# Contexts and latents turned by VectorE instead of TensorE, with the first scores moved ahead and up products in three passes

## What was changed

- The contexts of group 1 are loaded a second time in blocks (into `y`, free until then), and VectorE turns them; `make_q` of group 1 permutes its channels to match. TensorE's transposes of these contexts go.
- The latents of groups 1 to 3 are written to DRAM, read back in blocks, and turned by VectorE; ScalarE issues these transfers in groups 1 and 2, SyncE in group 3. TensorE's transposes of them go. The latent products of groups 1 to 3 are placed earlier, in other banks.
- In the front, the scores of batch 0 stand ahead of the transposes of batch 1's context, and the copies on ScalarE and VectorE follow that order.
- The up products of group 0 run in three passes over the channels, so that `hT_lo` and `up_lo` are waited for later.
- gamma and beta are loaded later, behind the down weights; GpSimd issues the transfer for `fc1` between the halves of up3; ScalarE's loop over groups is unrolled.

```diff
+        ctx_blocks_second = y[:].rearrange("p b (c w) -> p b c w", c=BLOCKS)
...
         def latent_bank(g, b):
-            return (ctx_bank, tok_bank)[b] if is_last(g) else lat_bank
+            return lat_bank if is_first(g) else (tok_bank, latT_bank)[b]
...   SyncE
+            def last_lat_blocks(b):
+                g = GROUPS - 1
+                sp.wait_ge(scaled_ready, nth(g, b))
+                sp.dma_start(lat_scratch[b], lat[:, b, :]).then_inc(lat_written[b], 16)
+                sp.wait_ge(lat_written[b], 16 * g)
+                sp.wait_ge(lat_turned, nth(g, b) - 2 * PAIR)
+                for a in range(BLOCKS):
+                    sp.dma_start(lat_blocks[quarter(a), b, :, :], blocks_of(lat_scratch[b])[a]
+                                 ).then_inc(lat_blocks_loaded[b], 16)
...
             load_piece("down0")
+            for b in range(PAIR):
+                load_ctx_blocks(1, b)
+            for j in range(1, UPS):
+                load_piece(f"down{j}")
+            for b in range(PAIR):
+                load_x(2, b)
+            sp.wait_ge(lo_ready["fc1"], lo_done("fc1"))
             for t, src in ((gamma, ln_gamma), (beta, ln_beta)):
...
-            for j in range(1, UPS):
-                load_piece(f"down{j}")
-            for b in range(PAIR):
-                load_x(2, b)
...   TensorE
+            def up_by_parts(j, c):
+                to, columns = up_of(j)[:, c * GT:(c + 1) * GT], slice(c * P, (c + 1) * P)
+                for k in range(KH):
+                    pe.matmul(to, up_hi[:, j, k, columns], hT_hi[:, k, :], start=k == 0, stop=False)
+                if j == 0 and c == 0:
+                    pe.wait_ge(hT_lo_ready, nth(0, PAIR - 1))
+                    pe.wait_ge(hT_lo_half_ready, 1)
+                for k in range(KH):
+                    pe.matmul(to, up_hi[:, j, k, columns], hT_lo[:, k, :], start=False, stop=False)
+                pe.wait_ge(lo_ready[f"up{j}"], lo_done(f"up{j}"))
+                for k in range(KH):
+                    mm = pe.matmul(to, up_lo[:, j, k, columns], hT_hi[:, k, :], start=False, stop=k == KH - 1)
+                return mm
...   up(g, j), group 0
-                    pe.wait_ge(hT_lo_ready, nth(g, 0))
-                    pe.wait_ge(hT_lo_half_ready, 1)
+                    pe.wait_ge(hT_hi_ready, nth(g, PAIR - 1))
+                    pe.wait_ge(hT_hi_half_ready, 1)
...   first_both
                 up(g, 0)
-                transpose_ctx(n, 0)
                 up(g, 1)
-                transpose_ctx(n, 1)
...   both
                 scores(n, 1)
+                latent(g, 0)
                 up(g, 2)
                 attend(n, 0)
                 up(g, 3)
                 attend(n, 1)
-                latent(g, 0)
-                down(g, 0, 0)
-                down(g, 0, 1)
                 latent(g, 1)
-                transpose_latent(g, 0)
-                down(g, 0, 2)
-                down(g, 0, 3)
-                transpose_latent(g, 1)
+                for j in range(UPS):
+                    down(g, 0, j)
                 routed(g, 0)
...   front
             transpose_q(0, 0)
+            spread_gates()
+            scores(0, 0)
             transpose_ctx(0, 1)
-            scores(0, 0)
-            spread_gates()
             transpose_q(0, 1)
...   last group
+            for j in range(UPS):
+                up(g, j)
+                if j < PAIR:
+                    latent(g, j)
+            for j in range(UPS):
+                down(g, 0, j)
             routed(g, 0)
...   ScalarE, both
+                scaled(g, 0)
+                write_lat(g, 0)
                 relu(g, 2)
                 square(g, 2)
+                load_lat_blocks(g, 0)
                 relu(g, 3)
                 square(g, 3)
-                scaled(g, 0)
                 scaled(g, 1)
+                write_lat(g, 1)
                 latT_hi_part(g, 0)
+                load_lat_blocks(g, 1)
+                whole_hT_hi(n, 0)
                 latT_hi_part(g, 1)
-                whole_hT_hi(n, 0)
                 whole_hT_hi(n, 1)
...   ScalarE, front
             x_hi_part(1)
-            ctxT_part(0, 1)
             act.wait_ge(gates_spread, 1)
             act.activation(gates[:], lat_bank[:, 0:2], ACT.Tanh).then_inc(tanh_ready, 1)
             exponentials(0, 0)
+            ctxT_part(0, 1)
             expertT_hi_part()
...   VectorE
+            def turn_lat(g, b):
+                dve.wait_ge(lat_blocks_loaded[b], 16 * BLOCKS * g)
+                if g > 1:
+                    dve.wait_ge(latT_lo_ready, nth(g, b) - PAIR)
+                dve.transpose(latT_whole[:, b, :, :], lat_blocks[:, b, :, :].rearrange("p c (k r) -> p k c r", k=KL)
+                              ).then_inc(lat_turned, 1)
...   VectorE, first_both
                 make_q(n, 0)
-                ctxT_part(n, 0)
+                turn_ctx(n, 0)
                 square_lo_part(g, 0)
                 make_q(n, 1)
-                ctxT_part(n, 1)
+                turn_ctx(n, 1)
                 square_lo_part(g, 1)
...   VectorE, both
                 make_h(n, 1)
+                turn_lat(g, 0)
                 router_weight(g, 1)
...
                 turn_h(n, 0)
+                turn_lat(g, 1)
                 turn_h(n, 1)
                 whole_hT_lo(n, 0)
+                latT_lo_part(g, 1)
                 whole_hT_lo(n, 1)
...   VectorE, front
             score_max(0, 0)
+            x_lo_part(1)
             qT_part(0, 1)
             whole_probs(0)
-            x_lo_part(1)
             score_max(0, 1)
...   GpSimd
-            for j in range(1, UPS):
+            for j in range(1, UPS - 1):
                 split_lo(f"up{j}")
+            split_lo("up3", (0,))
             add_whole("fc1")
+            split_lo("up3", (1,))
```

More of the change, by code:

```diff
@@ L134, in flamingo_block, with ctx_blocks_of @@
         q_sent = raw[:, PIECES.index("down2") % RING, :].rearrange("p (b d) -> p b d", b=PAIR)
+        lat_blocks = raw[:, PIECES.index("down3") % RING, 0:PAIR * LAT].rearrange(
+            "p (b c w) -> p b c w", b=PAIR, c=BLOCKS)
+        latT_whole = raw[:, PIECES.index("down3") % RING, PAIR * LAT:].rearrange("p (b k t) -> p b k t", b=PAIR, k=KL)
+        lat_scratch = nc.dram_tensor("lat_scratch", [PAIR, P, LAT], F32, kind="Internal").ap()
         h_scratch = nc.dram_tensor("h_scratch", [PAIR, P, HID], F32, kind="Internal").ap()
+        ctx_blocks_second = y[:].rearrange("p b (c w) -> p b c w", c=BLOCKS)
+        def ctx_blocks_of(n, b):
+            return ctx_blocks_second[:, b, :, :] if n == 1 else ctx_blocks[:, b, :, :]
         q_scratch = nc.dram_tensor("q_scratch", [PAIR, P, HID], F32, kind="Internal").ap()
@@ L163, in flamingo_block @@
         ctx_blocks_loaded = [sem(f"ctx_blocks_loaded{b}") for b in range(PAIR)]
+        lat_written = [sem(f"lat_written{b}") for b in range(PAIR)]
+        lat_blocks_loaded = [sem(f"lat_blocks_loaded{b}") for b in range(PAIR)]
+        lat_turned = sem("lat_turned")
         h_written = [sem(f"h_written{b}") for b in range(PAIR)]
@@ L365, in load_ctx @@
                     sp.wait_ge(v_lo_ready, nth_split(n, b) - PAIR)
-                    if n == PAIR:
-                        sp.wait_ge(ctxT_made, nth(n, b) - PAIR)
                 sp.dma_start(ctx[:, b, :], ctx_in[PAIR * n + b]).then_inc(ctx_loaded[b], 16)
@@ L373, in load_ctx_blocks @@
                     sp.wait_ge(lo_ready["up3"], lo_done("up3"))
-                else:
+                if n > 1:
                     sp.wait_ge(ctxT_ready, nth(n, b) - PAIR)
                 for a in range(BLOCKS):
-                    sp.dma_start(ctx_blocks[quarter(a), b, :, :], blocks_of(ctx_in[PAIR * n + b])[a]
+                    sp.dma_start(ctx_blocks_of(n, b)[quarter(a)], blocks_of(ctx_in[PAIR * n + b])[a]
                                  ).then_inc(ctx_blocks_loaded[b], 16)
@@ L434, in _ @@
             load_piece("down0")
-            for t, src in ((gamma, ln_gamma), (beta, ln_beta)):
-                sp.dma_start(t[:], src.rearrange("(a d) -> a d", a=1).to_broadcast([P, HID])
-                             ).then_inc(affine_loaded, 16)
+            for b in range(PAIR):
+                load_ctx_blocks(1, b)
             for j in range(1, UPS):
@@ L441, in _ @@
                 load_x(2, b)
+            sp.wait_ge(lo_ready["fc1"], lo_done("fc1"))
+            for t, src in ((gamma, ln_gamma), (beta, ln_beta)):
+                sp.dma_start(t[:], src.rearrange("(a d) -> a d", a=1).to_broadcast([P, HID])
+                             ).then_inc(affine_loaded, 16)
             for b in range(PAIR):
@@ L469, in _ @@
                 store(2, b)
+            for b in range(PAIR):
+                last_lat_blocks(b)
             store(GROUPS - 1, 0)
@@ L501, in transpose_ctx @@
                 pe.wait_ge(ctx_loaded[b], 16 * (n + 1))
[L503 to L506, removed]
                 transposed(turned_ctx_bank(n, b), ctx[:, b, :], ctxT_made)
@@ L627, in up @@
```

(101 more changed lines are left out.)

## The computation

```python
def _L0_xattn_ref(key, value, query):            # key = value = ctx
    sim = einsum('ncs,nds->ncd', key, query) * KC ** (-0.5)
    sim = softmax(sim, axis=1)
    return einsum('ncd,nds->ncs', sim, value)

def _L0_ffn_ref(h, gate_w, up_w, down_w, fc1_w, fc2_w, expert_w, gamma, beta):
    logits = einsum('bsh,he->bse', h, gate_w)
    routing_weights, _ = top_k(logits, 2)
    shared = einsum('bsi,ih->bsh', relu(einsum('bsh,hi->bsi', h, up_w)) ** 2, down_w)
    latent = einsum('bsh,hl->bsl', h, fc1_w)
    moe = einsum('bsl,lm->bsm', latent, expert_w) * sum(routing_weights, -1, keepdims=True)
    return layernorm(shared + einsum('bsl,lh->bsh', moe, fc2_w), gamma, beta)

x = x + tanh(g_xattn) * _L0_xattn_ref(ctx, ctx, layernorm(x))
x = x + tanh(g_ffn) * _L0_ffn_ref(layernorm(x), ...)
```

## The kernel as it stood

| what | value |
| --- | --- |
| median of 3 executions | 153.07 us (152.76 to 155.05) |
| profiled execution: own time, span | 152.55 us, 150.8 us |
| TensorE (PE) busy | 142.9 us, 95% of the span |
| VectorE (DVE), ScalarE (ACT), GpSimd (POOL) busy | 64%, 44%, 38% |
| chain that ended last: PE, DVE, DMA | 88%, 4%, 3% |
| granted TensorE clock, mean | 0.992 |
| a q written to DRAM, and a block of it read back, issue to landing | 2.1 us, 2.0 us |
| one of the 24 products of `down` for one batch | 0.23 us in the chain |

### Profiler output for the unedited kernel

The page is one execution under the profiler, slowest core; times in us unless marked ns, Lnnn a source line. Parts: engine busy times, 40 slices in busy tenths (PEclk is TensorE's granted clock), DMA queues, the critical chain, the costliest instruction groups (busy, mean ns, idle before and its releaser), DMA issues.

```text
span 150.8 us, 2753 instructions
## 1 busy us (share of the span) xinstructions
PE 142.9 (95%) x936; PEld 129.0 (86%) x936; DVE 96.4 (64%) x231; ACT 66.7 (44%) x125; POOL 57.0 (38%) x67
## 2 busy tenths in 40 slices
PE   7798899999999999999999999999999999999960
PEld 7684599999888899998888999999888999988960
DVE  1878877857895795877399975885294614131524
ACT  5559699977451108654121068441330264620000
POOL 1238999999819804311055113318001100000101
PEclk9999999999999999999999999999999999999996
DMA  5999998965133511442364201014201010000102
GB/s 159 318 338 371 345 372 312 198 127 152 38 137 106 179 70 70 139 139 92 123 210 123 88 21 49 0 70 138 71 0 70 14 60 0 2 0 4 70 0 70
DMA packets 17297, 18.26 MB, mean 121 GB/s; under 512 B 2053, under 2 KB 11781, under 8 KB 17285
## 3 DMA queue, kind: packets, MB, share of 16 engines
q1 hardware_dynamic: 16756, 17.59, 35.5%
q0 software_dynamic: 528, 0.52, 2.2%
HBM read 13.39 MB, written 4.19 MB: 117 GB/s over the span
## 4 chain that ended last, share of the span: by engine, by line
PE 88%; DVE 4%; DMA 3%; SPq 1%; issue 1%; ACT 0%; DVEq 0%
PE down_bank L486 12%; PE down_bank L484 12%; PE down_bank L485 12%; PE up_bank L484 8%; PE up_bank L486 8%; PE up_bank L485 8%; PE down_bank L525 5%; PE lat_bank L485 4%; PE lat_bank L484 4%; PE lat_bank L486 4%; DMA ctx<-in_ctx_dram 3%; PE tok_bank L491 1%; PE ctx_bank L484 1%; PE ctx_bank L485 1%; PE ctx_bank L486 1%; PE latT_bank L662 1%
## 5 line engine op out<-in xcount | busy, mean ns | idle before, releaser
L484 PE MATMUL up_bank<-hT_hi,up_hi 128*128 128x256 f32 x96 | 27.4, 285 | 0.4 <-DVE hT_lo L1025 0.4
L484 PE MATMUL down_bank<-down_hi,act_hi 128*128 128x512 f32 (+1 forms) x72 | 27.2, 377 | 0.0
L486 PE MATMUL up_bank<-hT_hi,up_lo 128*128 128x256 f32 x96 | 27.2, 283 | 0.0
L485 PE MATMUL up_bank<-hT_lo,up_hi 128*128 128x256 f32 x96 | 27.1, 283 | 0.0
L486 PE MATMUL down_bank<-down_hi,act_lo 128*128 128x512 f32 (+1 forms) x72 | 26.5, 368 | 0.0
L485 PE MATMUL down_bank<-down_lo,act_hi 128*128 128x512 f32 (+1 forms) x72 | 26.4, 367 | 0.0
L1393 POOL TENSOR_TENSOR rstd_y<-rstd_y,neg_half 128x1 f32<-128x1 f32 x8 | 4.4, 551 | 50.3 <-DVE rstd_y L1036 43.9
L874 ACT ACTIVATE up_bank<-up_bank 128x512 f32<-128x512 f32 x12 | 7.0, 585 | 29.3 <-PE up_bank L486 29.3
L1393 POOL TENSOR_TENSOR rstd_x<-rstd_x,neg_half 128x1 f32<-128x1 f32 x16 | 9.6, 639 | 27.0 <-DVE rstd_x L1036 15.2
L484 PEld LDWEIGHTS up_bank<-hT_hi,up_hi 128*128 128x128 f32 x96 | 18.4, 191 | 1.0 <-DVE hT_lo L1025 0.8
L485 PEld LDWEIGHTS up_bank<-hT_lo,up_hi 128*128 128x128 f32 x96 | 18.4, 191 | 0.2
(11 more groups left out here) (179 smaller groups left out, 332.2 us busy)
## 6 DMA issues: line engine op xcount, KB each, us to landing
xs<-in_x_dram SPq DMA_DIRECT2D x8, 256.0 KB, 3.6
ctx<-in_ctx_dram SPq DMA_DIRECT2D x8, 256.0 KB, 2.8
raw<-in_L_ffn_up_w_dram SPq DMA_DIRECT2D x4, 512.0 KB, 8.3
raw<-in_L_ffn_down_w_dram SPq DMA_DIRECT2D x4, 512.0 KB, 5.2
out_dram<-xs SPq DMA_DIRECT2D x7, 256.0 KB, 2.0
raw<-in_L_ffn_fc_w_dram SPq DMA_DIRECT2D x2, 512.0 KB, 7.7
raw<-in_ctx_dram SPq DMA_DIRECT2D x16, 64.0 KB, 2.4
q_scratch<-raw SPq DMA_DIRECT2D x4, 256.0 KB, 2.1
```

What stands on the lines that cost most here:

```text
L484: pe.matmul(to, a_hi, b_hi, start=begins, stop=False)
L485: pe.matmul(to, a_hi, b_lo, start=False, stop=False)
L486: mm = pe.matmul(to, a_lo, b_hi, start=False, stop=ends)
```

## Expected

TensorE, busy 142.9 of 150.8 us, was taken to bound the kernel; 0.9 us (contexts), 1.7 us (latents) and 0.8 us (front and up products) sum to 3.4 us off 153.07 us, so 149.7 us, between 148.6 and 151.9 us.

## On the chip

Change in run time: -0.45%.

The changed kernel took 152.22 us in the median of 22 executions, beside 152.63 us for the kernel before in the same sets; the ratio is 0.9955, with an interval of 0.9937 to 0.9973. By this ratio it is faster by 0.45%, some 0.7 us (the medians differ by 0.41 us), where 3.4 us were forecast. Its executions lie wider apart (150.8 to 153.0 us) than those of the kernel before (152.0 to 153.1 us), leaving out two executions above 154 us and one of 155.05 us before, which ran in a slower state and do not enter the ratio. The profiled execution took 152.19 us, its span is 150.4 us.

The account below looks back on a forecast made before the run.

Parts of the forecast that it names:

- That TensorE bounds the kernel, so that every product taken out wins its whole time: From first up product to last down product, work taken off TensorE's queue shortens the time one for one, absent new waits.
- 0.9 us for the transposes of the second pair's contexts: Group 1's contexts: eight transposes leave TensorE's queue, 0.44 us for each four, so 0.9 us won.
- 0.8 us for the front and the earlier up products: Front: scores pass ahead of a 0.8 us context wait, up products no longer need hT_lo; together 0.8 us won.
- 1.7 us for the transposes of six batches' latents: Groups 1 to 3: the latents' transposes leave TensorE's queue, 0.29 us for each two batches, so 1.7 us won.
- That late context blocks on full DMA engines might eat part of it, by holding VectorE: Context blocks landing on full DMA engines may hold in-order VectorE and the first square remainders, eating an unsized part of the gain.
- the rival to 156.7 us: Latents through DRAM: late blocks make TensorE wait some 2.3 us in each of three groups, 7 us; slower by over 2%: 0.06.

## Afterwards

### Why the prediction was wrong

**The main cause.** Ahead of the first latent product of the first group, TensorE alone does not bound the kernel: two other chains end less than a microsecond before TensorE comes to it, and they took back what was taken out of TensorE's queue there. In the kernel before, TensorE came to that product at 32.70 us. The remainder of fc1's weights, an accumulating DMA issued at 25.70 us, had landed 6.4 us later, at 32.1 us. The square remainder of the third up product, which has to be read out of the bank that the product writes, was done at 31.97 us (31.28 + 0.69). GpSimd's issue and the transfer's landing, VectorE's remainder, and TensorE's product, in the kernel before:

```profile
25.70 1.52 POOL L1388 DMA_DIRECT2D fc_lo<-raw  x1
```
```profile
fc_lo<-raw POOLq DMA_DIRECT2D x1, 512.0 KB, 6.4
```
```profile
31.28 0.69 DVE L1025 TENSOR_TENSOR act_lo<-lat_bank,act_hi 128x512 fp32r<-128x512 f32 x1 [0.69 <-ACT lat_bank L885]
```
```profile
32.70 0.37 PE L484 MATMUL lat_bank<-fc_hi,hT_hi 128*128 128x264 f32 x1
```

No wait is listed there, but the slack was 0.6 us. So of all that the change takes out of TensorE's time ahead of that product, at most some 0.6 us could reach the end, unless these two came sooner as well. In the traces of the changed kernel and its variants with TensorE's rate rising early, the transfer landed no sooner, but for the one with a load moved out of its way (below), and the square remainder at most 0.3 us sooner. The busy times of three stretches of the kernel before (stretch in us, its length, then PE, PEld (weight loads), DVE, ACT and POOL busy, the granted clock, the DMA engines' share, GB/s) show why:

```profile
20.00:24.00 4.00, 4.00 (x36) 4.00 (x35) 3.82 (x7) 3.97 (x7) 4.00 (x4) 1.00 0.93 337
24.00:28.00 4.00, 4.00 (x36) 4.00 (x35) 2.62 (x7) 3.90 (x8) 4.00 (x6) 1.00 0.79 252
28.00:32.00 4.00, 4.00 (x36) 4.00 (x35) 3.01 (x6) 3.94 (x7) 4.00 (x6) 1.00 1.15 225
```

By these rows ScalarE and GpSimd are as full there as TensorE. From the start of the first hT_hi to the end of that square remainder, a chain on ScalarE took 15.1 us in the kernel before (16.83 to 31.97 us) and in the changed kernel alike (18.39 to 33.52 us), although TensorE had less to do.

In an execution of the changed kernel with only the order of its front put back, and in one with four idle passes ahead of the first scores, TensorE had the up products behind it 1.3 and 1.5 us sooner than in the kernel before. It then waited for fc1's remainder 0.46 and 1.18 us, and began the latent product at 32.11 and 32.65 us, 0.6 us and nothing ahead of before. With one 512 KB load of down weights moved behind that transfer, and nothing else, the median fell from 152.22 to 150.73 us (the kernel before took 152.63 and 152.37 us in the two sets). The ratio to the kernel before fell from 0.9955 (0.9937 to 0.9973) to 0.9899 (0.9867 to 0.9931), with intervals that just do not touch.

What is decided at that product stays to the end: the time of the execution less the start of the product is 118.52 to 118.56 us in the five traces of the changed kernel and its variants, and 119.82 to 119.86 us in the three of the kernel before and its variants. So 1.3 us are won after it, and all else is won or lost ahead of it.

**The steps, one by one.**

- *That TensorE bounds the kernel, so that every product taken out wins its whole time.* This is the step that failed. It held after the first latent product and not ahead of it. That TensorE's row of waits was empty said that no wait came last, not by how much: fc1's remainder was there only 0.6 us ahead of TensorE, and ScalarE's chain 0.7 us.
- *0.9 us for the transposes of the second pair's contexts, and 0.8 us for the front and the earlier up products.* The work did go: in the two executions of its variants named above, TensorE had the up products of the first group behind it at 30.41 and 30.59 us instead of 31.89 us, 1.3 to 1.5 us of the 1.7 us. It was given back at the latent product. The new order of the first scores gave little of it: that order alone, in the kernel before, made the first hT_hi 0.22 us sooner and the time no different (ratio 1.0018, 0.999 to 1.0046).
- *1.7 us for the transposes of six batches' latents.* Right in kind, a little large: from the first latent product to the last statistics the changed kernel took 111.80 us, the kernel before 113.18 us, so 1.38 us. Between the first scores of groups 2 and 3, with two latents less to turn, the interval fell from 31.75 to 31.19 us, 0.56 us of the 0.58 us that two batches' transposes cost. The rest, with four latents less, gave 0.80 us instead of 1.16 us.
- *That late context blocks on full DMA engines might eat part of it, by holding VectorE.* Full DMA engines did, but by another transfer. From 20 to 24 us the engines were full in both kernels (mean busy share 0.93 and 1.08), but moved 337 GB/s before and 240 GB/s after (in the variants of the changed kernel 227 to 260 GB/s), with the blocks of the context (64 KB each, 4.2 us to landing) now ahead of the down weights; that these blocks lowered the rate was not tried by itself. In the changed kernel with the order of its front put back, GpSimd issued fc1's remainder 1.5 us sooner than before, at 24.17 us, and it still landed at 32.1 us, after 7.9 us instead of 6.4 us. The Trainium skill, page "Trainium Kernel Development and Optimization", section "Key Constraints", states that DMAs issued from different engines' queues run on the same DMA engines and interleave. The traces fit this: the same 512 KB took between 6.2 and 8.6 us beside different loads. They do not show it by itself, as one execution with the load moved away still took 8.0 us.
- *That the way of the latents through DRAM might hold TensorE (the rival to 156.7 us).* It did not: TensorE's waits list none for a latent; the nearest, ahead of the first routed product of group 2, widened two spacings by some 0.2 us together.

**A second loss, which the prediction had not at all.** In the profiled execution of the changed kernel TensorE's rate doubled late, near 10 us instead of 5 us: the first eight score passes took 2.07 us instead of 1.06 us, and the first hT_hi started at 18.39 us instead of 16.83 us. There not the transfer but ScalarE's chain, which moved with hT_hi by the same 1.56 us, held the first latent product, at 33.67 us. The late rise is not forced by the new order of the front: the kernel before with that order rose early, and so did the traces of all the other kernels run here. Nor does it begin with the 0.17 us in which TensorE idles ahead of the first scores: the two small products ahead of that hole were slow already (0.58 us, and 0.38 us in the kernel before), and with the load of down weights moved TensorE idled there for 0.36 us and stayed fast. Whether the hole made the slow stretch longer is not shown. With four idle passes put ahead of those two products the median was 151.6 us, ratio 0.9928 (0.9904 to 0.9952) against the changed kernel's 0.9955 (0.9937 to 0.9973); the intervals overlap. The Trainium skill, page "TensorE: Matmul & The Clock Gate", section "Part 1: The HAM clock gate (the "warmup" mystery)", states that the array begins at 1.2 GHz and goes to 2.4 GHz under sustained work, and that the number of slow matmuls at the start differs from run to run. The durations in the traces agree in kind: a rate that doubles between 5 and some 6 us in seven of them and near 10 us in one.

**What stays open.** How many executions of the changed kernel have the late rise, and so how the 1.4 us between its median (152.22 us) and its best executions (150.8 us) splits between the two losses. Only one of its executions was traced. With 118.5 us behind the first latent product, an execution of the median time started that product at about 33.7 us, an estimate from the traces: a late rise gives that (33.67 us), and so would a transfer that lands 1.1 us later than the latest one traced with an early rise (32.6 us). That moving one load brought six of ten executions down to 150.3 to 150.75 us speaks for the transfer as the larger share, provided that late rises were as frequent in that set, which no trace shows. What causes the late rise is not known.

### What to carry to other kernels

An engine that never waits may still come to a product only half a microsecond after the last of its other operands. Before one counts time taken out of the bounding engine as won, one should look, at each product that waits on another queue, for when each of its other operands was ready, DMA landings above all; the smallest of these slacks bounds the gain, unless the change brings that operand forward too. A stretch in which several engines are busy throughout, as TensorE, ScalarE and GpSimd here from 20 to 32 us, is not shortened by taking work from one of them alone, beyond such a slack. When transfers are added to a stretch in which the DMA engines are full, the one that is waited for first has to be kept free of those that are needed later.

### What the runs showed of the hardware that was not expected

The rate of TensorE in the front doubled near 5 us in one execution (the kernel before) and near 10 us in another (the changed kernel), with the same products up to the transposes of q, and the profile's granted clock was 1.00 in both; only the durations tell (four transposes of 128x128 in 0.66 us or 1.11 us). An accumulating transfer of 512 KB from SBUF to SBUF, issued between 24 and 26 us, took 6.2, 6.4, 6.6, 6.7, 7.9, 8.0 or 8.6 us to land. Issued 1.5 and 1.7 us sooner than in the kernel before, with the blocks of the contexts added ahead of the weights, it landed at 32.1 and 32.6 us, no sooner than the 32.1 us of the kernel before.
